# Two-layer graph attention on 8 cores: a reciprocal root with a re-arranged chain, and a last block in column halves stored from two queues

## The edit

`rsqrt` no longer forms the refined root and squares it again: it carries y*y*u through both factors, and beside that chain a second product z = -0.5/k * y * (p + c2), so that seven operations depend on one another instead of eight, and two more stand beside them. `rsqrt_column` is as it was. For the last block, scale and shift and the residual sum are issued as two operations each, on columns 0 to 191 and 192 to 383; SyncE's queue stores the first half and ScalarE's queue the second.

```diff
--- before.py
+++ after.py
@@ -48,6 +48,9 @@
 DVE_WEIGHTS = [(2, 3), (3, 2), (3, 3)]
 
 DVE_SPLITS = [(3, 2), (3, 3)]
+
+
+HALVES = (slice(0, H // 2), slice(H // 2, H))
 
 
 def ring_jobs():
@@ -231,6 +234,7 @@
         max_ready = sem("max_ready")
         out_ready = [sem(f"out_ready{x}") for x in range(2)]
         out_done = sem("out_done")
+        half_stored = sem("half_stored")
         dve_chain = sem("dve_chain")
         pool_chain = sem("pool_chain")
 
@@ -351,8 +355,10 @@
             sp.dma_start(out[0].rearrange("(b p) h -> p b h", p=P), xres[0][:, :, :]).then_inc(out_done, 16)
             for b in range(NB):
                 sp.wait_ge(out_ready[1], b + 1)
-                sp.dma_start(out[1, b * P:(b + 1) * P, :], xres[1][:, b, :]).then_inc(out_done, 16)
+                cols = slice(0, H) if b < NB - 1 else HALVES[0]
+                sp.dma_start(out[1, b * P:(b + 1) * P, cols], xres[1][:, b, cols]).then_inc(out_done, 16)
             sp.wait_ge(out_done, 16 * (1 + NB))
+            sp.wait_ge(half_stored, 16)
 
 
         @block.gpsimd
@@ -686,6 +692,8 @@
                 self_values(5, [b])
                 if b < NB - 1:
                     seed("hs", 5, b + 1)
+            act.wait_ge(out_ready[1], NB + 1)
+            act.dma_start(out[1, (NB - 1) * P:S, HALVES[1]], xres[1][:, NB - 1, HALVES[1]]).then_inc(half_stored, 16)
 
 
         @block.tensor
@@ -1080,15 +1088,21 @@
 
             def rsqrt(y, c=slice(0, NB)):
 
-                u, t, p = uvar[:, c], nt[:, c], q2[:, c]
+                u, t, p, z = uvar[:, c], nt[:, c], q2[:, c], halfvar[:, c]
                 yield from steps(dve.tensor_scalar(y.bitcast(I32), u.bitcast(I32), -0.5, RSQRT_GUESS, ALU.mult, ALU.add))
-                yield from steps(dve.tensor_tensor(t, y, y, ALU.mult))
+                squared = mark(dve.tensor_tensor(t, y, y, ALU.mult))
+                halved = mark(dve.tensor_scalar(z, y, -0.5 / RSQRT_SCALE, None, ALU.mult))
+                yield
+                dve.wait_ge(dve_chain, squared)
                 yield from steps(dve.tensor_tensor(t, t, u, ALU.mult))
                 yield from steps(dve.scalar_tensor_tensor(p, t, RSQRT_C1, t, ALU.add, ALU.mult))
-                yield from steps(dve.scalar_tensor_tensor(y, p, RSQRT_C2, y, ALU.add, ALU.mult))
-                yield from steps(dve.tensor_tensor(t, y, y, ALU.mult))
-                yield from steps(dve.scalar_tensor_tensor(t, t, -0.5 / RSQRT_SCALE, u, ALU.mult, ALU.mult))
-                yield from steps(dve.scalar_tensor_tensor(y, t, 1.5, y, ALU.add, ALU.mult))
+                once = mark(dve.scalar_tensor_tensor(t, p, RSQRT_C2, t, ALU.add, ALU.mult))
+                dve.wait_ge(dve_chain, halved)
+                mark(dve.scalar_tensor_tensor(z, p, RSQRT_C2, z, ALU.add, ALU.mult))
+                yield
+                dve.wait_ge(dve_chain, once)
+                yield from steps(dve.scalar_tensor_tensor(t, p, RSQRT_C2, t, ALU.add, ALU.mult))
+                yield from steps(dve.scalar_tensor_tensor(y, t, -3.0 * RSQRT_SCALE, z, ALU.add, ALU.mult))
 
             def rsqrt_column(y, c):
 
@@ -1175,15 +1189,15 @@
                 return mark(dve.scalar_tensor_tensor(rows_of[q][:, b, :], rows_of[q][:, b, :], mean[:, b:b + 1],
                                                      vec[:, V_LN_A if q < 4 else V_GAMMA, :], ALU.subtract, ALU.mult))
 
-            def affine(q, b):
-
-                return dve.scalar_tensor_tensor(rows_of[q][:, b, :], rows_of[q][:, b, :], ctx_rs[:, b:b + 1],
-                                                vec[:, V_LN_B if q < 4 else V_BETA, :], ALU.mult, ALU.add)
-
-            def add_rows(q, b):
+            def affine(q, b, c=slice(0, H)):
+
+                return dve.scalar_tensor_tensor(rows_of[q][:, b, c], rows_of[q][:, b, c], ctx_rs[:, b:b + 1],
+                                                vec[:, V_LN_B if q < 4 else V_BETA, c], ALU.mult, ALU.add)
+
+            def add_rows(q, b, c=slice(0, H)):
 
                 x = q % 2
-                return dve.scalar_tensor_tensor(xres[x][:, b, :], rows_of[q][:, b, :], 0.0, xres[x][:, b, :],
+                return dve.scalar_tensor_tensor(xres[x][:, b, c], rows_of[q][:, b, c], 0.0, xres[x][:, b, c],
                                                 ALU.max, ALU.add)
 
             def residual(q):
@@ -1264,6 +1278,12 @@
                 dve.wait_ge(dve_chain, variance)
                 yield from rsqrt(ctx_rs[:, c], c) if b == 1 else rsqrt_column(ctx_rs[:, c], c)
                 dve.wait_ge(dve_chain, centred)
+                if b == NB - 1:
+                    shifted = [mark(affine(5, b, half)) for half in HALVES]
+                    for half, done in zip(HALVES, shifted):
+                        dve.wait_ge(dve_chain, done)
+                        add_rows(5, b, half).then_inc(out_ready[1], 1)
+                    return
                 shifted = [mark(affine(5, j)) for j in bs]
                 yield
                 for j, done in zip(bs, shifted):
```

## What the kernel has to compute

```python
h = relu(layernorm(x));  x = x + L0(h, adj, ...)
h = relu(layernorm(x));  x = x + L1(h, adj, ...)

# L0, twice:
u = (h @ m_left.T) / sqrt(H) on and above the diagonal, (h @ m_right.T) / sqrt(H) below it
attention = exp(u) * adj / (sum(exp(u) * adj) + 1e-10)
ctx = attention @ (h @ W_lin.T + b_lin)
h = relu((ctx - mean) / (std + 1e-3) * a + b)

# L1:
attn = softmax(h @ h.T / sqrt(H)) * adj / (sum + 1e-10)
ctx = upper(attn) @ h_left + diag(attn) * h_self + lower(attn) @ h_right
o = relu((ctx - mu) / sqrt(var + 1e-12) * gamma + beta)
```

## The kernel as it stood

| | before |
|---|---|
| median time | 260.99 us (260.86 to 261.04) |
| profiled execution: time | 260.77 us |
| profiled execution: span, slowest core | 259.1 us |
| PE busy | 245.4 us (95%) |
| DVE (VectorE) busy | 167.4 us (65%) |
| ACT (ScalarE) busy | 113.6 us (44%) |
| POOL (GpSimd) busy | 100.2 us (39%) |
| mean granted TensorE clock | 0.984 to 0.989 |
| stores of stage 5 | 4 of 192 KB, median 2.1 us to landing |

### One profiled run, no edit

How to read it: one execution, slowest core, us unless ns; L and a number is a source line. 1 busy time by engine, 2 the same in 40 slices (tenths; PEclk the granted TensorE clock), 3 DMA queues, 4 the chain that set the end, 5 groups by cost and what they waited for, 6 DMA issues and landing times.

```text
span 259.1 us, 4873 instructions; the slowest of 8 cores (257.6 to 259.1 us)
## 1 busy us (share of the span) xinstructions
PE 245.4 (95%) x1422; PEld 233.1 (90%) x1422; DVE 167.4 (65%) x512; ACT 113.6 (44%) x211; POOL 100.2 (39%) x117
## 2 busy tenths in 40 slices
PE   5999999999999999999999999999999999999930
PEld 5998899889999889999898999999999999999920
DVE  1644774345758143659547898836886767879884
ACT  2453325752176522176543236745366644343200
POOL 2198007744059900057540012496009762420000
PEclk9999999999999999999999999999999999999985
DMA  6997008923000200000011000000000000000321
GB/s 142 288 323 243 0 1 221 281 76 110 8 3 0 91 0 3 1 0 4 0 44 51 0 0 0 4 0 3 0 1 4 0 1 3 1 3 0 127 76 41
DMA packets 4729, 13.94 MB, mean 54 GB/s; under 512 B 608, under 2 KB 2656, under 8 KB 4448
## 3 DMA queue, kind: packets, MB, share of 16 engines
q1 hardware_dynamic: 4272, 13.05, 16.7%
q10 hardware_dynamic: 432, 0.59, 0.8%
HBM read 12.06 MB, written 1.57 MB: 53 GB/s over the span
## 4 chain that ended last, share of the span: by engine, by line
PE 87%; DVE 6%; issue 4%; POOL 1%; DVEq 0%; ACT 0%; POOLq 0%; ACTq 0%
PE ring L694 15%; PE ring L696 15%; PE ring L695 14%; PE score L694 6%; PE score L695 6%; PE score L696 6%; PE score L1005 3%; PE ring L751 3%; PE ring L750 3%; PE ring L754 3%; PE ring L910 3%; PE score L999 1%; PE ring L838 1%; PE ring L825 1%; PE ring L844 1%
## 5 line engine op out<-in xcount | busy, mean ns | idle before, releaser
L397 POOL TENSOR_TENSOR td<-td,adjt 128x512 f32<-128x512 f32 x13 | 16.7, 1300 | 78.8 <-ACT td L516 78.8
L391 POOL TENSOR_TENSOR d_lo<-td,d_hi 128x512 fp32r<-128x512 f32 (+1 forms) x22 | 30.3, 1395 | 14.4 <-ACT d_hi L545 14.4
L694 PE MATMUL ring<-w_hi,ht_hi 128*128 128x384 f32 x93 | 31.5, 339 | 0.0
L696 PE MATMUL ring<-w_hi,ht_lo 128*128 128x384 f32 x93 | 31.3, 337 | 0.0
L695 PE MATMUL ring<-w_lo,ht_hi 128*128 128x384 f32 x93 | 31.1, 335 | 0.0
L1308 DVE TENSOR_TENSOR mix<-ring,mix 128x512 fp32r<-128x512 f32 x24 | 15.8, 688 | 23.2 <-ACT mix L474 23.2
L694 PE MATMUL score<-mix,ht_hi 128*128 128x384 f32 (+1 forms) x96 | 29.9, 312 | 0.1
L696 PE MATMUL score<-mix,ht_lo 128*128 128x384 f32 (+1 forms) x96 | 29.6, 308 | 0.0
L695 PE MATMUL score<-mix,ht_hi 128*128 128x384 f32 (+1 forms) x96 | 29.6, 308 | 0.0
L694 PE MATMUL ring<-hl_hi,d_hi 128*128 128x386 f32 x84 | 28.6, 341 | 0.0
L696 PE MATMUL ring<-hl_hi,d_lo 128*128 128x386 f32 x84 | 28.5, 340 | 0.0
(11 more groups left out here) (182 smaller groups left out, 607.4 us busy)
## 6 DMA issues: line engine op xcount, KB each, us to landing
w_stage<-in_w SPq DMA_DIRECT2D x7, 576.0 KB, 4.5
adjt<-in_adjt SPq DMA_DIRECT2D x2, 1024.0 KB, 9.8
adjn<-in_adj SPq DMA_DIRECT2D x2, 640.0 KB, 11.8
vec<-in_vec SPq DMA_DIRECT2D x1, 960.0 KB, 13.2
xres<-in_x SPq DMA_DIRECT2D x2, 384.0 KB, 8.0
out<-xres SPq DMA_DIRECT2D x1, 768.0 KB, 3.9
out<-xres SPq DMA_DIRECT2D x4, 192.0 KB, 2.1
adjt<-in_w SPq DMA_DIRECT2D x1, 576.0 KB, 10.1
```

The costliest lines, as they stand in the source:

```text
L391: pool.tensor_tensor(d_lo[:, J, 0:w], td[:, J, 0:w], d_hi[:, J, 0:w].bitcast(F32), ALU.subtract).then_inc(weight_lo, 1)
L397: pool.tensor_tensor(td[:, J, 0:S], td[:, J, 0:S], adjt[s % 2][:, J, :], ALU.mult).then_inc(weight_done, 1)
L694: pe.matmul(dst, a[0], b[0], start=start, stop=False, skip_group_check=onto_seed)
L696: return pe.matmul(dst, a[1], b[0], start=False, stop=stop, skip_group_check=onto_seed)
```

## Measured

Change in run time: -0.24%.

The changed kernel takes 260.33 us (median of 9 runs, 260.06 to 260.60 us) where the kernel before takes 261.01 us (9 runs): a ratio of 0.9976, 95% interval 0.9966 to 0.9986, or 0.68 us less, with 0.37 to 0.89 us inside the interval.

What follows compares the result with a forecast made beforehand. The prediction took TensorE, busy 95% of the span, as the bound, and VectorE's chain from about 239 us on. Terms 0.05 + 0.20 + 0.05 + 0.20 = 0.50 us gave 260.5 us, range 259.9 to 261.0 us.

Steps and rivals of the forecast that it cites:

- The root of blocks 0 and 1: In the VectorE tail: one dependent step of 0.27 us goes, an added operation costs 0.07 us, net 0.20 us gained.
- Eight of the ten roots run under TensorE's work and buy nothing: Before about 239 us: TensorE's work hides eight of ten roots, so a shorter chain gains nothing there.
- A gain of 0.05 us near 147 us: Mid-kernel: one root stands ahead of a TensorE gap of some 0.1 us; shortening it was counted as 0.05 us.
- The last block in halves, 0.05 us: Last block on VectorE: half-width operations overlap and hide latency, so the second half ends at about 256.69 us, 0.05 us earlier.
- the half of the scale: Last block on VectorE: the half-width first operation was to take about 0.39 us, where the whole takes 0.62 us.
- The store, 0.20 us: Last store: half the bytes, in rows of 768 bytes, against a transfer of some 0.6 us; 0.20 us gained.
- The other side, a store from ScalarE's queue that lands 1 us later: Kernel end: ScalarE's queue, idle since the loads, lands its store 1 us later than SyncE's, giving 261.5 us; slower had chance 0.08.

## Review

### Why the prediction came out right, and which of its steps did not

The measured 260.33 us lie within 0.2 us of the predicted 260.5 us, but that is luck in part: the sum had two terms missing, worth 0.50 us, and its own terms fell short by 0.46 us, most of it in one that had the wrong sign. The main causes are these: the stores of the last block in two halves from two queues bring 0.40 us, and the shorter root 0.18 us net, since it gains 0.49 us in the second layer and gives 0.31 us back earlier, most of it to a pause of VectorE. Term by term, by stretches of one profiled execution of each kernel that move with one part of the change and stay put when it is undone: 0.26 us from the root of graph 0's rows (the stretch with TensorE's gap near 236 us, 10.22 to 9.96 us), 0.19 us from the root of blocks 0 and 1 (4.34 to 4.15 us), 0.24 us beyond the span from the second queue (1.78 to 1.54 us), 0.16 us from the half stores inside the span (last residual sum to end, 2.29 to 2.13 us) and 0.04 us between blocks 0 and 3, which moves with the root and is not explained; less 0.31 us given back, 0.25 us near 147 us (2.92 to 3.17 us) and 0.06 us in the 101 us ahead of it, which hold an earlier pause of VectorE that the kernels with long early roots don't show. That is 0.58 us of the 0.68 us; the rest is within the interval of 0.37 to 0.89 us.

**The root of blocks 0 and 1: right.** Forecast were 0.20 us for this root, which stands in the tail where no work of TensorE hides it: one dependent step of 0.27 us less 0.07 us for an operation beside it. Measured were 0.19 us, in every kernel with the short root there. The Trainium skill, "VectorE: DVE Perf Modes", section "Rules for kernel authors", advises for chained operations to "Minimize op *count*, not sems". This chain does the opposite, one more operation and one waited step fewer, and is faster; the measurement decides.

**"Eight of the ten roots run under TensorE's work and buy nothing": wrong, by 0.26 us.** The prediction set them at nothing because the list of TensorE's waits has none that VectorE ends there. The root of graph 0's rows at 230 us, one of the eight, stands ahead of the split of block 1's values into high and low part, and TensorE waited for that near 236 us. The gap was only some 0.2 us from start to start, and 0.03 us behind the listed end of the product before, so no wait of TensorE listed it; and the row operation behind the root had its wait put down to TensorE. From its first step to its last the root now takes 1.62 us instead of 1.88 us, and that takes the gap away: 0.26 us. With the long root put back everywhere it returned in full (10.23 us).

**A gain of 0.05 us near 147 us, from a root ahead of a small gap of TensorE: wrong in sign.** The chain behind that root did get 0.08 us shorter, but the gap grew by 0.25 us. VectorE pauses at fixed places of its instruction stream; the added operations shifted other instructions to record 443, which had come up behind a running row operation, and the pause there now stands in the chain, where it cost 0.33 us. With the long root in the eight places ahead of the second layer's rows that loss was gone and a pause at record 955 cost 0.32 us in the tail instead, so the kernel was no faster for it (ratio 0.9979 against 0.9976). So it is the count of instructions ahead of a place, not the root's steps, that lost the time. The Trainium skill, "Runtime: NRT & Kernel Launch", section "Instruction fetch mechanics", says that an engine's instructions are refilled in blocks of 256 and that crossing a block is mostly hidden. The spacing here is half of that, 127 or 128 records, and a pause on the chain is not hidden. Loads of 8 KB of instructions start 0.54 to 0.94 us after record 443 in all eight kernels, so the places go with the loading of instructions; that the pause is a wait for one is shown by no run here.

**The last block in halves, 0.05 us: nothing.** Two halves of each operation took 1.28 us, as the two whole ones had. The idle 0.10 us between them was filled and the halves overlap by 0.09 us, but two halves of the scale took 0.75 us where the whole took 0.62 us, and two of the sum 0.62 us where the whole took 0.56 us. The term that was too small is the half of the scale, put at 0.39 us and measured at 0.42 us.

**The store, 0.20 us: about right inside the span, short of the whole.** Inside it 0.16 us were measured, and 0.25 us with the long root, where no core's last store was slower than the others'. With both halves on one queue it is 0.09 us, and with the whole block from ScalarE's queue nothing that stands out of the scatter (2.29 us as before): a second queue gains inside the span only together with the halves, since it spares the second half its turn (issued 0.08 us after the last residual sum instead of 0.23 us). The larger part lies where the prediction did not look, between the end of the slowest core's span and the device time: 1.78, 1.77 and 1.75 us on average in the three kernels in which SyncE alone stores, 1.54 to 1.56 us in the five in which ScalarE's queue takes one store, whole or half, last or not. The prediction had no term for it; its 0.24 us are more than half of what the stores bring here.

**The other side, a store from ScalarE's queue that lands 1 us later, did not come:** on the core of the rows 96 KB landed in 1.7 us from it and in 1.6 us from SyncE's, and over the eight cores in 1.7 to 1.9 us and 1.6 to 1.9 us.

### What to carry to other kernels

Follow each dependent chain to the engine that bounds the kernel even where the listed waits show nothing: a gap of 0.2 us was missing from the list, and closing it was worth 0.26 us. Compare stretches between named instructions, core by core, when a change is smaller than the scatter of a core's start, and subtract the span from the time, since a change at the end can act beyond the last instruction. Adding or removing instructions shifts an engine's pauses, so look at "issue" idle time on the chain before crediting or blaming the edit itself.

### What the runs showed of the hardware

- VectorE pauses at places of its instruction stream that are 127 or 128 records apart or a multiple of that: 0.23 to 0.31 us of idle time without a releaser at records 188, 315, 443 and 955, not each of them in every kernel. At record 443 of the kernel before none shows, behind a running operation. A pause on the chain cost 0.33 us in one place and 0.32 us in another. A load of 8 KB of instructions starts within 1 us after records 315, 443 and 955 where a pause shows there, and after record 443 in every kernel. What the pause waits for was not found.
- The device time exceeded the slowest core's span, on average, by 1.75 to 1.78 us where only SyncE's queue stored results, by 1.54 to 1.56 us where ScalarE's queue stored one piece. It is neither the number of SyncE's stores (five both before and after the change) nor the order of the two. The cause lies outside the instructions that the trace holds and stays open.
- On VectorE a second small operation beside a dependent step is free while the chain only waits: the dependent steps stayed 0.27 us apart with it. Put ahead of row work that was ready, it cost 0.07 us.
